# Adjacency blocks as the stationary operand in a two-layer graph convolution, with node-major products

**Profile.** The page is one execution under the profiler, slowest core; times in us unless marked ns, Lnnn a source line. Parts: engine busy times, 40 slices in busy tenths (PEclk is TensorE's granted clock), DMA queues, the critical chain, the costliest instruction groups (busy, mean ns, idle before and its releaser), DMA issues.

```text
span 106.8 us, 1748 instructions; the slowest of 8 cores (105.0 to 106.8 us)
## 1 busy us (share of the span) xinstructions
PE 87.8 (82%) x628; PEld 48.4 (45%) x628; DVE 62.8 (59%) x234; ACT 40.4 (38%) x95; POOL 33.3 (31%) x53
## 2 busy tenths in 40 slices
PE   0002899998608699999999999999999999999990
PEld 0000276797403122454545445455445456454870
DVE  1083999866499896478971849930463434055321
ACT  6004799951700088225252064544460304040000
POOL 2000789999999921700005243000000000000000
PEclk9999999999855555999999999999999999999999
DMA  0999999591000000000000000000000000000211
GB/s 11 230 264 295 331 319 320 94 334 45 0 0 6 0 3 0 0 0 0 6 0 3 3 0 0 0 0 0 6 0 0 0 0 0 0 0 6 98 49 49
DMA packets 3609, 6.60 MB, mean 62 GB/s; under 512 B 400, under 2 KB 2192, under 8 KB 3600
## 3 DMA queue, kind: packets, MB, share of 16 engines
q1 hardware_dynamic: 3600, 6.49, 20.8%
HBM read 5.96 MB, written 0.52 MB: 61 GB/s over the span
## 4 chain that ended last, share of the span: by engine, by line
PE 63%; DVE 13%; POOL 8%; DMA 7%; ACT 3%; issue 2%; SPq 1%; POOLq 0%
PE psY L447 31%; PE psY L453 15%; DMA A<-in_adj_dram 7%; POOL ATh L230 6%; DVE ATl L684 5%; PE psT L609 2%; PE psY L609 2%; POOL A L217 2%; PE psW L468 2%; PE psT L468 2%; PE psW L402 1%; PE psW L406 1%; PE psW L401 1%; ACT absA L282 1%; ACT ATh L330 1%
## 5 line engine op out<-in xcount | busy, mean ns | idle before, releaser
L447 PE MATMUL psY<-ATh,Zh 128*128 128x512 f16 x72 | 28.5, 396 | 0.2 <-ACT Zh L295 0.2
L447 PE MATMUL psY<-ATl,Zh 128*128 128x512 f16 x72 | 28.4, 394 | 0.0
L453 PE MATMUL psY<-ATh,Zl 128*128 128x512 f16 x72 | 18.3, 379 | 0.0
L684 DVE SCALAR_TENSOR_TENSOR ATl<-A,ascale,ATh 128x1024 f16<-128x1024 f32 x7 | 11.8, 1685 | 3.5 <-POOL ATh L230 2.1
L282 ACT ACTIVATE absA<-A,tiny 128x1024 bf16<-128x1024 f32 x8 | 9.1, 1140 | 7.5 <-DMA A<-in_adj_dram 7.5
L230 POOL TENSOR_SCALAR ATh<-A,ascale 128x1024 f16<-128x1024 f32 x7 | 11.7, 1675 | 0.5
L447 PEld LDWEIGHTS psY<-ATh,Zh 128*128 128x128 f16 x72 | 7.2, 101 | 9.3 <-ACT Zh L295 1.8
L447 PEld LDWEIGHTS psY<-ATl,Zh 128*128 128x128 f16 x72 | 7.2, 100 | 7.9 <-issue 0.8
L453 PEld LDWEIGHTS psY<-ATh,Zl 128*128 128x128 f16 x72 | 7.0, 98 | 8.3
L295 ACT ACTIVATE Zh<-psT,zrow 128x128 f16<-128x128 f32 x8 | 2.5, 363 | 14.7 <-PE psT L468 14.7
L386 PE MATMUL psW<-ident,wmax 128*1 128x128 f32 x2 | 0.6, 396 | 9.0 <-DVE wmax L689 9.0
(11 more groups left out here) (190 smaller groups left out, 170.3 us busy)
## 6 DMA issues: line engine op xcount, KB each, us to landing
A<-in_adj_dram SPq DMA_DIRECT2D x8, 512.0 KB, 10.6
x_in<-in_x_dram SPq DMA_DIRECT2D x2, 256.0 KB, 4.9
D<-in_adj_dram SPq DMA_DIRECT2D x8, 64.0 KB, 13.1
out_dram<-U SPq DMA_DIRECT2D x4, 128.0 KB, 1.8
w_in<-in_L_gnn_weight_dram SPq DMA_DIRECT2D x1, 448.0 KB, 15.8
w_in<-in_L_gnn_Ws_dram SPq DMA_DIRECT2D x1, 192.0 KB, 4.9
bias_b<-in_L_gnn_bias_dram SPq DMA_DIRECT2D x1, 64.0 KB, 14.7
```

The costliest lines, as they stand in the source:

```text
L447: nc.tensor.matmul(psY[a][:, :], Zh[p % 2][:, k, :], at[:, k, half(a)], start=(k == 0 and at is ATh), stop=False)
L453: last = nc.tensor.matmul(psY[a][:, :], Zl[p % 2][:, k, :], ATh[:, k, half(a)], start=False, stop=(k == M - 1))
L684: nc.vector.scalar_tensor_tensor(ATl[:, k, :], A32[:, k, :], ascale[:, k:k + 1], ATh[:, k, :], ALU.mult, ALU.subtract).then_inc(at_lo, 1)
```

**Old kernel.**

| what | before |
|---|---|
| median time, 3 runs | 107.61 us |
| profiled execution, slowest core: span | 106.8 us |
| TensorE matmul busy | 87.8 us (82%), 628 matmuls |
| VectorE busy | 62.8 us (59%) |
| ScalarE busy | 40.4 us (38%) |
| GpSimd busy | 33.3 us (31%) |
| chain that ended last | TensorE 63%, VectorE 13%, GpSimd 8% |

**Task.**

```python
def reference(x, adj, Ws, bias, weight_1):   # x (8, 1024, 128), adj (1024, 1024), all float32
    h = maximum(layernorm(x), 0)
    # first layer: L = -(dinv A dinv), A = adj without its diagonal, dinv = 1/sqrt(row sums of A)
    T1 = L @ h
    T2 = 2 * L @ T1 - h
    x = x + h @ Ws[0] + T1 @ Ws[1] + T2 @ Ws[2] + bias
    h = maximum(layernorm(x), 0)
    # second layer: the same adj twice, so that the weights of equal powers add up
    X1 = adj @ h; X2 = adj @ X1; X3 = adj @ X2
    return x + h @ w[0] + X1 @ (w[1] + w[4]) + X2 @ (w[2] + w[5]) + X3 @ (w[3] + w[6])
```

**Modification.** In each pass a 128x128 block of the adjacency is now stationary and a 128x128 tile of features moves, so a product comes out tile by tile with nodes on the partitions. Every tile has all of its passes behind one another and is handed to VectorE (R) at once; there are no transposes back and no copy U. The products of the second layer's h with four weight matrices come out node-major for each tile, with one ScalarE copy of 512 columns (HV) from which Zh and Zl of product 2 are split. Product 2 is done by columns k = 0 to 3 for all eight output tiles, between the weight products, and then by tiles for k = 4 to 7. The diagonal blocks of products 2 to 4 are read from ADh and ADl instead of being copied back. The output is stored as eight tiles. In the diff "..." marks what is left out, of removed code too (it is printed above).

```diff
+        HV = sb("HV", [P, M, 4, F])
+        XV = sb("XV", [P, M, F])
+        R = sb("R", [P, M, F])
+        result = sb("result", [P, M, F])
...
+        Y_BANKS = (psY[0], psY[1], psT[1], psT[0])
...
-        def back_in(t):
-            return (psT if t % Q < 2 else psW)[t // Q][:, (t % 2) * F:(t % 2 + 1) * F]
...
+        def y_tile(p, t):
+            if p == 2:
+                return Y_BANKS[t // 2][:, (t % 2) * F:(t % 2 + 1) * F]
+            return Y_BANKS[t % 4][:, 0:F]
...
+            for t in range(M):
+                sp.wait_ge(result_made, t + 1)
+                sp.dma_start(out[t], result[:, t, :]).then_inc(out_landed, 16)
+            sp.wait_ge(out_landed, 16 * M)
...
-            def product_to_sbuf(p, a):
-                act.wait_ge(mm_done, 2 * p + a + 1)
-                for c, copied in ((0, u_first), (1, u_second)):
-                    nc.scalar.activation(U[:, chunk(a, c)], psY[a][:, c * CHUNK:(c + 1) * CHUNK], ACT.Copy).then_inc(copied, 1)
-            def hv_transposed(v, a, ps, job):
-                act.wait_ge(vt_ps, job + 1)
-                nc.scalar.activation(hVT[:, v, half(a)], ps[:, :], ACT.Copy, scale=wback[:, 1:2]).then_inc(vt_done, 1)
+            def hv_to_sbuf(t):
+                act.wait_ge(hv_ps, t + 1)
+                nc.scalar.activation(HV[:, t, :, :].rearrange("p v f -> p (v f)"), psW[2 + t % 2][:, :], ACT.Copy,
+                                     scale=wback[:, 1:2]).then_inc(hv_copied, 1)
+            def sums_hi(p, t, scale):
+                act.wait_ge(r_made, max(p - 2, 0) * M + t + 1)
+                split_hi(p, t, R[:, t, :], scale)
...
-            for a in range(2):
-                product_to_sbuf(0, a)
-                for t in tiles(a):
-                    act.wait_ge(r1_done, t + 1)
-                    split_hi(1, t, R1[:, t, :], zrow1)
-            product_to_sbuf(1, 0)
+            for t in range(M):
+                sums_hi(1, t, zrow1)
             deviation(1, slice(0, Q))
             normalise(1, x2, tiles(0)[:1], xn_done)
-            product_to_sbuf(1, 1)
-            transposed_hi(2, psW[2])
+            transposed_hi(2, psW[0])
             act.wait_ge(z_scale, 2)
-            act.wait_ge(z3_ps, 1)
-            for k in tiles(0):
-                split_hi(2, k, psT[0][:, in_bank(k)], zw1)
...
+            for t in range(M):
+                if t == 3:
+                    transposed_hi(3, psW[1])
+                hv_to_sbuf(t)
+                act.wait_ge(hv_copied, t + 1)
+                split_hi(2, t, HV[:, t, 0, :], zw1)
+                if t == 0:
+                    deviation(2, slice(Q, M))
+                    normalise(2, x2, tiles(1)[:1], xn_done)
             for p, scale in ((3, zrow2), (4, zrow3)):
                 for t in range(M):
-                    act.wait_ge(t_done, (p - 1) * Q + t // 2 + 1)
-                    split_hi(p, t, back_in(t), scale)
-                    if p == 3 and t == Q - 1:
-                        hv_transposed(2, 1, psW[3], 5)
+                    sums_hi(p, t, scale)
...
-            def high_passes(p, a, ks):
+            def adjacency(part, p, k, t):
+                if p >= 2 and k == t:
+                    return (ADh if part is ATh else ADl)[:, t, :]
+                return part[:, k, node_tile(t)]
+            def product(p, t, ks, first=True):
+                z, zl = Zh[p % 2], Zl[p % 2]
                 for k in ks:
+                    if p >= 2 and k == t:
+                        pe.wait_ge(adl_done, k + 1)
                     pe.wait_ge(z_hi, z_ready(p, k))
-                    if p == 2 and k // Q == a:
-                        pe.wait_ge(diag_back, k + 1)
-                    for at in (ATh, ATl):
-                        nc.tensor.matmul(psY[a][:, :], Zh[p % 2][:, k, :], at[:, k, half(a)], start=(k == 0 and at is ATh),
-                                         stop=False)
-            def low_passes(p, a, ks):
-                for k in ks:
+                    h, l = adjacency(ATh, p, k, t), adjacency(ATl, p, k, t)
+                    nc.tensor.matmul(y_tile(p, t), h, z[:, k, :], start=first and k == ks[0], stop=False)
+                    nc.tensor.matmul(y_tile(p, t), l, z[:, k, :], start=False, stop=False)
                     pe.wait_ge(z_lo, z_ready(p, k))
-                    last = nc.tensor.matmul(psY[a][:, :], Zl[p % 2][:, k, :], ATh[:, k, half(a)], start=False, stop=(k == M - 1))
+                    last = nc.tensor.matmul(y_tile(p, t), h, zl[:, k, :], start=False,
+                                            stop=(k == M - 1 and (p != 2 or t % 2 == 1)))
                     if k == M - 1:
-                        last.then_inc(mm_done, 1)
-            def rest_of_half(p, a, first):
...
+                        last.then_inc(y_done, 1)
+            def bank_read(p, t):
+                if p == 1:
+                    pe.wait_ge(x2_done, t + 1)
+                elif p == 4:
+                    pe.wait_ge(result_made, t + 1)
+                else:
+                    pe.wait_ge(r_made, max(p - 1, 0) * M + t + 1)
+            def head(p, early):
+                for t in (0, 1):
+                    if p > 1:
+                        bank_read(p - 1, 2 * t + 1 if p == 3 else t + 4)
+                    product(p, t, range(early))
+                for t in (0, 1):
+                    product(p, t, range(early, M), first=False)
+            def later_tile(p, t):
+                if t >= 4:
+                    bank_read(p, t - 4)
+                elif p > 0:
+                    bank_read(p - 1, 2 * t + 1 if p == 3 else t + 4)
+                product(p, t, range(M))
+            def hv_products(t):
+                if t >= 2:
+                    pe.wait_ge(hv_copied, t - 1)
+                pe.wait_ge(w_lo, 2)
+                pe.wait_ge(hT_lo, 3 + t // Q)
+                weight_products(psW[2 + t % 2][:, :], t, slice(0, 4 * F), 1).then_inc(hv_ps, 1)
+            def column_of_product(k):
+                for t in range(M):
+                    if k == 0 and t % 2 == 0:
+                        bank_read(1, 4 + t // 2)
+                    product(2, t, [k], first=(k == 0 and t % 2 == 0))
...
-            high_passes(0, 0, range(FIRST))
-            pe.wait_ge(b_cols, 1)
-            nc.tensor.matmul(psY[1][0:5, 0:P], bcolp[:, :].bitcast(BF16).rearrange("p (j h) -> p j h", h=2)[:, :, 1],
-                             ident_bf[:, :], start=True, stop=True).then_inc(b_row_ps, 1)
-            high_passes(0, 0, range(FIRST, M))
-            pe.wait_ge(b_row, 1)
-            to_partitions(psY[1], ones_rows_bf[:, :], bdiag[:, :], 5, b_bc_ps)
-            low_passes(0, 0, range(M))
+            for k in range(M):
+                for t in (0, 1):
+                    product(0, t, [k], first=(k == 0))
+                if k == 3:
+                    pe.wait_ge(z_lo, z_ready(0, 3))
+                    pe.wait_ge(b_cols, 1)
+                    nc.tensor.matmul(psT[0][0:5, 0:P], bcolp[:, :].bitcast(BF16).rearrange("p (j h) -> p j h", h=2)[:, :, 1],
+                                     ident_bf[:, :], start=True, stop=True).then_inc(b_row_ps, 1)
+                if k == 5:
+                    pe.wait_ge(b_row, 1)
+                    to_partitions(psT[0], ones_rows_bf[:, :], bdiag[:, :], 5, b_bc_ps)
+            pe.wait_ge(z_lo, z_ready(0, M - 1))
+            later_tile(0, 2)
             pe.wait_ge(b_bound_read, 1)
-            high_passes(0, 1, range(FIRST))
+            for t in range(3, M):
+                later_tile(0, t)
+            for t in (0, 1):
+                bank_read(0, t + 4)
+                product(1, t, range(M - 2))
+            for t in (0, 1):
+                product(1, t, range(M - 2, M), first=False)
+            for t in range(2, M - 1):
+                later_tile(1, t)
             pe.wait_ge(hw_copied, Q)
-            transposes_back(0, 0)
-            rest_of_half(0, 1, FIRST)
-            high_passes(1, 0, range(FIRST))
-            transposes_back(0, 1)
-            rest_of_half(1, 0, FIRST)
-            high_passes(1, 1, range(2))
-            transposes_back(1, 0)
-            rest_of_half(1, 1, 2)
             pe.wait_ge(xn_done, 4)
-            norm_transposes(2, psW[2])
-            def first_z_and_v2(a):
...
+            norm_transposes(2, psW[0])
+            later_tile(1, M - 1)
+            hv_products(0)
+            hv_products(1)
+            hv_products(2)
+            column_of_product(0)
+            hv_products(3)
             pe.wait_ge(xn_done, 6)
-            pe.wait_ge(vt_done, 1)
-            norm_transposes(3, psW[3])
-            high_passes(2, 1, range(FIRST, Q))
...
+            norm_transposes(3, psW[1])
+            column_of_product(1)
+            column_of_product(2)
+            hv_products(4)
+            hv_products(5)
+            column_of_product(3)
+            hv_products(6)
+            hv_products(7)
+            for t in range(M):
+                product(2, t, range(Q, M), first=False)
```

(201 more changed lines are left out.)

35 lines of the change are left out of this document (8 added, 27 removed).

**After the run.** New time over old: 1.1002, so slower.

The changed kernel takes 118.56 us (118.20 to 119.64, 4 runs), beside 107.66 us for the kernel before on the same chip: ratio 1.1002, 95% interval 1.0959 to 1.1046. It is 10.9 us slower. The ratio leaves out the run of 119.64 us, in which one half of the cores was over 1% slower than the other. The profiled execution took 118.36 us, its slowest core's span is 116.6 us. The two are not the same, other than was said of the time before: in every execution measured behind the change the time is 1.7 to 1.9 us above the span of the slowest core. The two spans, 106.8 and 116.6 us, are 9.8 us apart.

The account below looks back on a forecast made before the run. TensorE's stream was taken to set the pace from 38 us: 107.6 - 4.4 + 2 - 0.3 = 104.9 us. Waits of 2.5 + 3 + 1.7 + 1 made 113.1; 112.6 us was predicted, range 108.5 to 115.5.

Parts of the forecast that it names:

- what stands against the shorter stream: TensorE's new waits for handed-over operands, 2.5 + 3 + 1.7 + 1 us, set against a stream alone of 104.9 us.
- overlap: Some waits may overlap, so 112.6 us was taken instead of 113.1; with only about 1.5 us of waits left, 106.4 us.
- the clock: TensorE's granted clock: the prediction has no term for it.
- The stream of matmuls: TensorE's work without waits, from 107.6 us: 4.4 us less, about 2 us more, 0.3 us less, giving 104.9 us.
- the 40 transposes: 32 transposes back and 8 of x2 removed from TensorE; two take 0.22 us, so 4.4 us saved.
- 960 narrow passes: 240 passes of 512 columns each become four of 128, 0.224 us against 0.216, costing about 2 us.
- the four waits: TensorE's waits at product 3's start 2.5 us, between products 1 and 2 3 us, before the last four columns 1.7, at product 0 1.
- the start of product 3: Hand-over of eight tiles lasts 9 us, starting 4 us before product 2's end; product 3 has 2.7 us of work: 2.5 us waiting.
- the last columns of product 2: Each weight product needs over 1.1 us of ScalarE copy and split against 0.65 of TensorE: some 1.7 us more.
- The wait at the start: Product 0 needs Zl at once instead of after all high passes: 1 us.
- The wait around the normalisation: Between products 1 and 2, the first tile's Zl stands behind the whole second normalisation on VectorE: 3 us.
- end: The last store is half as large and its addition narrower: perhaps 0.3 us saved.

**Why the direction was right and the size was wrong.**

The main cause: TensorE, which before had next to no gap behind 38 us, now waits at 16 more places for operands that VectorE and ScalarE hand over, and it loses 10.8 us at them. (The loss is the time from the start of the matmul before to the start of the one that waited, less what that takes without a wait: 0.056 us for 128 columns, 0.216 for 512.) Three edits that only change the order of instructions (product 0's high passes first; VectorE's sum of the next tile before the split of this one; Zl of product 2's first tile before the second normalisation's factors) bring the time from 118.56 to 109.31 us. Node-major products and narrow passes stay in that kernel. So it is the order of the hand-over that costs the time, and not the orientation of the product. The kernel before had all three of these orders, and the change dropped them along with the transposes. Its high passes came first; VectorE summed the next tile before it split this one (0.52 us per tile in its trace), or summed a whole half before any split; and the first Zl of product 2 were made before the normalisation's factors.

The step of the forecast that failed is the price of what stands against the shorter stream: it put the waits at 8.2 us in sum and took half a microsecond off for overlap, and it put the clock at nothing. The trace has 10.8 us of waits, and two stretches at half clock that the kernel before did not have, from 42 to 48 us and behind 92 us, for which the estimates below are 1.4 to 3.1 us.

- **That the kernel would be slower was right, the size was half of the measured one.** The forecast was 112.6 us with 108.5 to 115.5; 118.56 us was measured.
- **The stream of matmuls was priced right.** The forecast had 4.4 us for the 40 transposes that go and 2 us for 960 narrow passes at 0.056 us. The old kernel with narrow passes alone took 109.26 us, 1.5 us more than 107.72. No run tests the 4.4 us by itself. The Trainium skill has, in TensorE: Matmul & The Clock Gate, section "Wait — 56ns, not 53.3ns?", 55 to 56 ns from start to start for 128 columns; the trace agrees, with 0.056 us. The same page, section "Back-to-back issue gap", has about 81 ns for 128 columns in a stream with weight loads. The measurement decides against that here: four passes with their weight loads took 0.22 to 0.23 us.
- **Two of the four waits were sized right.** At the start of product 3 the forecast was 2.5 us, from a hand-over of 1.1 us per tile against 0.67 us of matmuls. The trace has 1.15 us per tile and 2.3 us of lost starts; with the sum made one tile ahead the kernel took 115.80 us, and these waits were gone. In the last columns of product 2 it was 1.7 us, and the trace has 1.6.
- **The wait at the start was mis-sized: 1 us forecast, 2.8 measured.** The forecast saw that the first pass waits for Zl. It overlooked a second wait of 1.3 us at k = 4: VectorE splits tiles 4 to 7 only behind the row maxima of the bounds, and TensorE issues the small matmul for these behind k = 3. With high passes first the kernel took 116.17 us.
- **The wait around the normalisation was mis-sized: 3 us forecast, 4.1 measured.** The wait for Zl of the first tile is 1.8 us of it from start to start. With this Zl made before the factors of the normalisation the kernel took 116.80 us, though half of the wait came back as one for ScalarE's copy. Also there are 1.1 us before the transposes of the first half's normalised tiles, which the forecast did not price, and three waits of 0.4 to 0.5 us.
- **The clock was left out altogether.** Before, the granted clock was back from 0.50 to 1.00 at 42 us; after, on the slowest core, it was 0.50 until 45 us and 0.69 from 45 to 50 us, and TensorE had stood idle for 1.0 and 1.3 us in that stretch. It fell again between 90 and 95 us (0.75), behind the waits at the start of product 3. Both levels are the 1.2 and 2.4 GHz ones. From the time spent at half rate, less the waits in it, this is about 1.4 + 1.7 = 3.1 us, an estimate that takes the matmuls as the only bound. One core of the same execution, with the clock back at 42 us and no second fall, had a span of 114.5 us against 116.6. It was already 0.7 us ahead at product 0's waits, so its faster clock gained it 1.4 us: at four more places it waited for the hand-over instead, which cost it 1.8 us.
- **The forecast was rounded down for overlap that did not come.** It took 112.6 for a sum of 113.1 us, since waits might overlap. They lie one after the other on TensorE's stream: start 2.8, normalisation 4.1, last columns 1.6 and product 3's start 2.3 make 10.8 us.

The sum by the trace and the runs: 107.7 - 4.4 (transposes, not tested alone) + 1.5 (narrow passes) - 0.3 (end, an estimate that no run tests) + 10.8 (waits) + 3.1 (clock, estimated) = 118.4 us, against 118.56 measured. So close a fit is in part luck, since the clock's term could be half as large. A kernel whose products 1 to 4 read product 0's operands and so never waited for their own took 112.28 us: 6.3 us of the loss hang on those waits and on the clock's second fall, which went with them. In the kernel with the three edits TensorE still loses 5.1 us at ten waits, counted the same way. Without them the new form should be faster than the kernel before, an estimate that no run tests.

**What to carry to other kernels.**

When a loop is turned round, ask what the old order was covering, and carry it over where the new form allows: here the old one ran all high passes of a half before the first Zl was needed, and the new one needs Zl in its third pass. Where two engines hand a tile to and fro, let the first one start the next tile before it waits for the second; that alone took the tile from 1.15 to 0.7 us here. Price the waits of the engine that sets the pace as a plain sum, from start to start, and then ask what the clock does behind them. Where the time is that of the slowest core, look at the other cores before you price an edit: with the sums one tile ahead, seven cores had spans 1.9 to 4.6 us shorter than the slowest one, whose clock alone had fallen again.

**What the runs showed of the hardware.**

A wait costs TensorE more than its idle time in the trace says. A narrow pass lasts 0.22 us from start to end, but the next can start 0.056 us behind it; when it must wait, the idle time is counted only from the modelled end. At 89.62 us the trace counts 0.17 us of idle, while the pass before had started at 89.23: 0.39 us from start to start, 0.33 lost. The 8.2 us of idle time at all 17 waits are 11.4 us by this count.

The three edits together gave more than the sum of each: 109.31 us against the 111.6 us that the single gains sum to. In the runs of single edits a stall elsewhere, or one core's clock, took back a part: with the sums one tile ahead, the clock of one core in eight fell to half at 72 us in the profiled execution, and that core, 1.65 us later by this, set the time.
